# The state's share of the first attention's numerators, computed by token in the bank of the turned rest

### What does this kernel compute?

```python
def _L0_attn_a_ref(x, causal_mask, W_qkv, W_out):      # x: (32, 512, 256), 16 heads of 16
    q, k, v = (to_heads(t) for t in jnp.split(x @ W_qkv, 3, axis=-1))
    phi_q, phi_k = jax.nn.elu(q) + 1.0, jax.nn.elu(k) + 1.0
    k_cum = jnp.cumsum(phi_k, axis=2)
    kv_cum = jnp.cumsum(jnp.einsum('bhsi,bhsj->bhsij', phi_k, v), axis=2)
    numer = jnp.einsum('bhsi,bhsij->bhsj', phi_q, kv_cum)
    denom = jnp.einsum('bhsi,bhsi->bhs', phi_q, k_cum) + 1e-6
    return (numer / denom[..., None]).transpose(0, 2, 1, 3).reshape(B, S, D) @ W_out

x = x + _L0_attn_a_ref(_layernorm(x), ...)   # the attention that the change touches
x = x + _L0_ffn_ref(_layernorm(x), ...)      # relu(x W1' + b1) W2' + b2, weights in -1, 0, 1
x = x + _L0_attn_b_ref(_layernorm(x), ...)   # softmax attention, window of 64
x = x + _L0_ffn_ref(_layernorm(x), ...)
```

### What does the change do?

For every chunk after the first, `numer` no longer multiplies the state with the transposed queries. `turn_numer` does it instead, with the chunk of transposed queries as weights and the state as moving data, so that the product comes out by token and starts the bank `Q[2]`; the transposes of the chunk's own share then accumulate on it. These products stand ahead of the wait for ScalarE's copy and behind the wait for the sum of the chunk before. The state is stored 17 wide in place of 32, and the memset of its padding is gone.

```diff
-        a_state = sb("a_state", [P, NT - 1, KB, HB, VW])
+        a_state = sb("a_state", [P, NT - 1, KB, HB, HV])
...
                         for r in (2 * pair, 2 * pair + 1):
                             cols = slice(r * P, (r + 1) * P)
-                            if ch:
-                                for j in range(4):
-                                    k, e = divmod(j, 2)
-                                    pe.matmul(Q[3][VW * j:VW * (j + 1), cols], a_state[:, ch - 1, k, 2 * r + e, :],
-                                              a_qT[:, k, ch * P:(ch + 1) * P],
-                                              start=(r == 0), stop=False, skip_group_check=True)
                             for j in range(4):
                                 k, e = divmod(j, 2)
                                 mm = pe.matmul(Q[3][VW * j:VW * (j + 1), cols], a_v[:, ch, k * HB + 2 * r + e, :],
                                                a_s[:, ch % 2, r, j * P:(j + 1) * P],
-                                               start=(ch == 0 and r == 0), stop=True, skip_group_check=True)
+                                               start=(r == 0), stop=True, skip_group_check=True)
...
                     def turn_numer(ch):
-                        pe.wait_ge(a_ne, a * NT + ch + 1)
                         if ch:
                             pe.wait_ge(a_out, a * NT + ch)
                         else:
                             pe.wait_ge(a_st, (a + 1) * (NT - 1))
+                        before = Q[2][:, :].rearrange("p (r k e j) -> p r k e j", r=4, k=KB, e=2)
+                        if ch:
+                            for k in range(KB):
+                                pe.matmul(before[:, :, k, :, 0:HV], a_qT[:, k, ch * P:(ch + 1) * P],
+                                          a_state[:, ch - 1, k].rearrange("p (r e) j -> p r e j", r=4),
+                                          start=(k == 0), stop=False, skip_group_check=True)
+                        pe.wait_ge(a_ne, a * NT + ch + 1)
                         for r in range(4):
-                            mm = pe.transpose(Q[2][:, r * P:(r + 1) * P], a_nT[:, r], ident)
+                            mm = pe.matmul(Q[2][:, r * P:(r + 1) * P], a_nT[:, r], ident, is_transpose=True,
+                                           start=(ch == 0 and r == 0), stop=True, skip_group_check=True)
                         mm.then_inc(a_nt, 1)
...
-                            mult = dve.tensor_tensor(a_state[:, ch, k, :, 0:HV],
+                            mult = dve.tensor_tensor(a_state[:, ch, k],
...
-            pool.memset(a_v[:, :, :, HV:VW], 0.0)
-            pool.memset(a_state[:, :, :, :, HV:VW], 0.0).then_inc(ones_set, 1)
+            pool.memset(a_v[:, :, :, HV:VW], 0.0).then_inc(ones_set, 1)
```

### What did one profiled run look like?

One profiled execution on the slowest core, in us unless ns is written; L12 is line 12 of the kernel. 1 busy time (PEld: TensorE's weight loads), 2 busy tenths in 40 slices (PEclk: granted clock), 3 DMA queues, 4 the chain that ended last, 5 costly groups with the idle time before them and its releaser, 6 DMA issues. The chain is left out here.

```text
span 3093.2 us, 79316 instructions
## 1 busy us (share of the span) xinstructions
PE 2935.6 (95%) x27332; PEld 2329.8 (75%) x27332; DVE 2363.1 (76%) x5980; ACT 1845.7 (60%) x3717; POOL 461.7 (15%) x1048
## 2 busy tenths in 40 slices
PE   5799999999999999999999999999999999999987
PEld 4677777777777777777777777777777777777765
DVE  5677788777788777788777788777788777888754
ACT  2356665566665566665566665566665566665565
POOL 4111111111111111111111111011111011111010
PEclk8999999999999999999999999999999999999998
DMA  2000000000000000000000000000000000000000
GB/s 65 8 11 17 16 16 3 14 16 16 16 16 3 14 16 16 16 16 3 14 16 16 16 16 3 14 16 16 16 16 3 14 16 16 16 16 3 15 11 17
DMA packets 42116, 44.86 MB, mean 15 GB/s; under 512 B 2640, under 2 KB 41424, under 8 KB 42064
## 3 DMA queue, kind: packets, MB, share of 16 engines
q1 hardware_dynamic: 42064, 44.20, 4.7%
HBM read 21.12 MB, written 16.78 MB: 12 GB/s over the span
## 5 line engine op out<-in xcount | busy, mean ns | idle before, releaser
L981 ACT ACTIVATE f_r<-HID,b1c 128x512 f32<-128x512 f32 x512 | 352.3, 688 | 501.0 <-PE HID L430 499.1
L450 PE MATMUL Y<-w2t,f_hh 128*128 128x256 f32 x2048 | 549.4, 301 | 4.8 <-DVE f_hl L1322 4.8
L450 PE MATMUL Y<-w2t,f_hl 128*128 128x256 f32 x2048 | 512.1, 283 | 0.0
L1322 DVE TENSOR_TENSOR f_hl<-f_r,f_hh 128x512 fp32r<-128x512 f32 x512 | 352.6, 689 | 127.9 <-ACT f_hh L982 119.6
L430 PE MATMUL HID<-ff_xh,w1t 128*128 128x512 f32 x1024 | 432.3, 422 | 4.6 <-DVE ff_xl L1314 4.6
L450 PEld LDWEIGHTS Y<-w2t,f_hh 128*128 128x128 f32 x2048 | 389.0, 190 | 47.9 <-issue 28.5
L430 PE MATMUL HID<-ff_xl,w1t 128*128 128x512 f32 x1024 | 406.9, 397 | 0.0
L450 PEld LDWEIGHTS Y<-w2t,f_hl 128*128 128x128 f32 x2048 | 391.0, 191 | 3.1
L982 ACT ACTIVATE f_hh<-HID,b1c 128x512 fp32r<-128x512 f32 x512 | 350.5, 685 | 0.0
L1428 DVE TENSOR_TENSOR a_s<-Q,cst 128x512 f32<-128x512 f32 x384 | 249.1, 684 | 52.1 <-PE Q L576 52.1
L1159 ACT ACTIVATE a_qz<-Q 128x512 f32<-128x512 f32 x512 | 280.0, 611 | 1.6 <-PE Q L780 1.6
(11 more groups left out here) (193 smaller groups left out, 7314.2 us busy)
## 6 DMA issues: line engine op xcount, KB each, us to landing
x<-in_x SPq DMA_DIRECT2D x32, 512.0 KB, 4.3
out<-x SPq DMA_DIRECT2D x32, 512.0 KB, 3.0
b_vm<-b_v SPq DMA_DIRECT2D x64, 96.0 KB, 2.1
x<-in_w SPq DMA_DIRECT2D x2, 512.0 KB, 4.0
a_s<-in_w_qkv SPq DMA_DIRECT2D x1, 768.0 KB, 5.0
ff_xn<-in_w SPq DMA_DIRECT2D x1, 512.0 KB, 6.7
f_r<-in_w SPq DMA_DIRECT2D x1, 512.0 KB, 7.0
cst<-in_const SPq DMA_DIRECT2D x1, 389.0 KB, 5.5
```

The source lines that it names most:

```text
L450: mm = pe.matmul(Y[t // 2][:, (t % 2) * D:(t % 2 + 1) * D], h[:, fb % 2, t * P:(t + 1) * P], w2t[:, fb, :], start=False, stop=(fb == FB - ...
L981: act.activation(f_r[:, fb % 2, :], banks[fb % 2][:], ACT.Relu, bias=b1c[:, fb:fb + 1]).then_inc(f_rr, 1)
L1322: dve.tensor_tensor(f_hl[:, fb % 2, :], f_r[:, fb % 2, :], f_hh[:, fb % 2, :], ALU.subtract).then_inc(f_lo, 1)
```

### How long did it take before?

| what | value |
|---|---|
| time, median of 3 runs | 3095.37 us (3094.39 to 3095.38) |
| span of the profiled execution | 3093.2 us |
| PE busy | 2935.6 us, 95% |
| PEld busy (weight loads, overlapping PE) | 2329.8 us, 75% |
| DVE busy | 2363.1 us, 76% |
| ACT busy | 1845.7 us, 60% |
| POOL busy | 461.7 us, 15% |

### What happened to the run time?

About level: a run takes 0.25% less time than it did.

| | before | changed |
|---|---|---|
| time, median | 3095.56 us | 3086.22 us |
| all runs | 3094.39 to 3097.66 us (6) | 3083.0 to 3091.3 us (6) |
| span of the profiled execution | 3093.2 us | 3089.5 us |
| PE busy | 2935.6 us | 2913.1 us |
| records of PE | 27332 | 24644 |

The ratio is 0.9975, with a 95% interval from 0.9965 to 0.9985: 9 us faster, where 25 us had been forecast. The time lies inside the stated range, the gain is little more than a third of the forecast.

What follows compares the result with a forecast made beforehand. TensorE, filling 95% of the span, was taken to bound the kernel; 84 us removed against 43 us added shortens its stream by 41 us, of which 25 us was to remain after waits: 3070 us, range 3050 to 3089 us.

Steps and rivals of the forecast that it cites:

- TensorE bounds the kernel: Whole kernel: TensorE's rows fill 95% of the span, and in the first attention its stream has few holes.
- 84 us of products leave the stream: Numerators: sixteen 32-column state products per chunk go, four groups at 0.22 us, 0.88 us per chunk over 96 chunks.
- The new products cost 0.45 us per chunk, 43 us: Behind the scores: two full-width float32 products per chunk, priced like the state sums, 43 us over 96 chunks, no added switch.
- Of 1.29 us per sequence about 0.5 us is lost to waits, and 0.78 us is kept: First attention: waits take about 0.5 us of the 1.29 us saved per sequence; 0.78 us times 32 sequences gives 25 us.
- one wait for the masks: First chunk with a state, second pair of numerators: the 0.44 us taken from the first pair becomes a wait for VectorE.
- one for the residual: Last chunk's turn: TensorE comes a little early and waits for VectorE's sum into the residual, which ends at 1073.67.
- VectorE starts earlier as the scores come earlier, so part returns: First attention: earlier scores let VectorE start earlier, returning part of the time lost to waits; no separate size given.

### Why the prediction had the right sign and too large a size

The main cause of the measured outcome: half of what the change took off TensorE became waits. Products worth 2.64 us of TensorE per sequence (0.88 us in each of three chunks) were removed, and the stretches of the timeline that hold them became only 1.32 us shorter; the full-width products that took their place cost 1.17 us; the step of the loop shrank by 0.19 us, from 92.94 to 92.76 us, which over 31 steps is 6 of the 9.3 us measured.

- **TensorE bounds the kernel.** True on average (95% busy), and it misled. In the changed kernel TensorE stands 0.31 us for VectorE's masks in the second chunk, 0.51 us for ScalarE's emptying of the feed-forward's hidden bank in the third and 0.17 us for the masks in the fourth, and all of the three came with the change. From start to start, with the up-projection of the fourth chunk that follows VectorE's read of the hidden bank, these four places became 0.38, 0.44, 0.38 and 0.15 us longer. An engine that is busy nearly all the time can still be paced by two others at the places where it has to meet them.
- **84 us of products leave the stream, at 0.22 us for a group of eight records.** Right: for each pair of tiles the group of sixteen records that is left takes 0.57 or 0.58 us where both together took 1.01 us, 0.44 us per pair and 0.88 us per chunk.
- **The new products cost 0.45 us per chunk, 43 us, and no switch between tile forms is added.** Low by a tenth. The 0.45 us was read at one place, between feed-forward products; at 1047.26, ahead of the scores, the same four records took 0.56 us in the kernel before. From the start of the new products to the first transpose it is 0.56 us too (1059.38 to 1059.94), and the stretch from the last score to the work behind the turn (the transposes of the numerators) grew by 0.50 us. In the last chunk the turn's stretch grew by 0.60 us, 0.11 us of it in the up-projection ahead of the products. In the third chunk, however, they filled a hole of 0.45 us in which TensorE had waited for the normalised values, so that they cost 0.06 us there. So they take some 1.5 us of TensorE per sequence where 1.35 us had been forecast. Left out altogether they gave back 25.5 us.
- **Of 1.29 us per sequence about 0.5 us is lost to waits, and 0.78 us is kept.** This is the step that failed, by its size. The loss behind the removed products was 1.32 us; with the 0.11 us in the last chunk's up-projection and less the 0.45 us of the filled hole it is 0.98 us, twice the forecast's 0.5 us. Of the 0.63 us that are missing from the forecast's 0.78 us this is 0.48 us, and the dearer products are 0.16 us; 0.15 us is kept by this count, 0.19 us by the length of the step. The forecast counted one wait for the masks and one for the residual. The wait for the masks came in the second chunk, and again in the fourth. The one for the residual did not: that sum ended at 1072.03, and the products that need it started at 1072.15, straight behind the up-projection. Two chains weren't seen. One is that from the transpose of the normalised values over ScalarE's copy and VectorE's remainder to the projection, 1.37 us, in which TensorE has only 0.94 us of work left, the transposes and the second pair's numerators. The other is ScalarE's two passes over the hidden bank, 1.3 us from the end of the up-projection, which had ended at 1063.94, just as TensorE came for that bank at 1064.09 in the kernel before. The products that left had hidden both, with 0.06 and 0.15 us to spare.
- **VectorE starts earlier as the scores come earlier, so part returns.** It did, and it isn't enough: each chunk's chains start from TensorE's own scores or transposes and keep their length.

What shows it. With the removed products of the first pair of tiles (0.44 us per chunk) done again in their old place, ahead of the transpose of the normalised values and of the last masks, the kernel took 3102.7 us, 16.5 us more than the changed one, where their work is 42 us of TensorE: they were free in the third and the fourth chunk, and in the second they cost 0.41 us, as they delay the transpose and the chain behind it. The same work moved behind the transpose cost 6.0 us, 0.14 us per step. With the removed products of the second pair done again instead, behind the wait for the last mask, the kernel took 3119.9 us, 33.7 us more. And with VectorE's masks halved, half a down-projection moved into the second chunk's hole and the next norm moved behind the third chunk's numerators, the kernel before took 3090.2 us and the changed one 3067.7 us: 22.5 us apart, not 9.3. What each of these three edits gives was not measured apart.

The Trainium skill, Perfetto Trace Analysis, section "Optimization Strategies", says that when the matmul engine idles for others, it is the engines blocking the critical path that have to be optimised. The trace agrees, with the 12.7 us that TensorE waited for ScalarE's hidden bank in 25 steps of the changed kernel and that is not among the waits of the kernel before, and with the 22.5 us that the change is worth once these waits are relieved.

What stays open: 3 of the 9.3 us are not seen in the length of a step. The mean granted clock does not explain them, as executions of both kernels at an equal one are 8 to 9 us apart; where in the rest of the program they lie was not traced.

### What carries over to other kernels?

Before counting on work taken off the busiest engine, follow from each place where it leaves to the next wait on either side: take the end of what that wait is for, subtract it from the time at which the engine arrives now, and only that slack comes through. Ask it for every chain that passes there, those over an engine that is 60% busy too. Where the chains end together, as here, removing work in front of one uncovers the next, and the better move is to put other work of the busy engine into the hole: 0.44 us of products in each hole were free where they delayed no chain, and the same products 0.4 us earlier in the order were not.

### What did the runs show of the hardware?

- Sixteen products in tiles of 32 columns and two full-width ones carry the same share of the numerators at 0.88 and at 0.50 us of TensorE. The moving data of the old ones are 128 queries per tile, those of the new ones 136 columns of the state.
- A group of sixteen records in tiles of 32 columns costs 0.57 us between full-width work, though groups of eight follow each other at 0.22 us: some 0.13 us are left over for the change of the tile form. They come once per run of such groups and not once per group: eight groups of eight in a row took 1.88 us in the fourth chunk of the kernel before (1070.36 to 1072.24), 0.12 us over eight times 0.22 us. No run took the change of form out alone. The Trainium skill, TensorEngine Tiling (Array Packing), section "Key Properties", says that changing the tiling mode, not just the tile, drains the engine; the trace agrees with these 0.13 us. The new full-width products added no such change, but they took 0.56 us from their start to the transposes behind them, 0.11 us more than the 0.45 us that products of the same size took between feed-forward ones; why is open.
- Transposes that add to a product already in the bank took as long as those that overwrite it: their records have a median of 273 ns in both kernels. Nor did the spread output of the new products (17 of every 32 columns) cost anything: 279 ns a record, against 278 ns for the state sums, whose output is dense.
